# Edge picks as split bf16 products in a four-layer graph network, some of them amid the typed products, and one register load per attention phase

## The edit

The picks multiply bf16 instead of fp32. A value that needs more than bf16 is split into its bf16 rounding and the rest, and the two are accumulated in one PSUM bank; the source number is split by bits. The selection matrices are bf16. The picks of codes, target and tile number (24 matmuls of 440 columns) are made within the typed products, ahead of their fourth group of tiles. The other 52 picks (306 columns, four of them 196) follow the typed products, and the weights are turned behind them. ScalarE clears half of PSUM and VectorE the other half. VectorE copies the codes out of PSUM and makes its picks' operands in another order. `tile7` gets a buffer of its own. In attention `load_tiles` loads the tile numbers of all 32 units once, at the beginning of a phase, into registers of their own.

```diff
+            def pick(out_ap, values, sel, lo, n):
+                for j in range(4):
+                    for part_no, value in enumerate(values):
+                        last = pe.matmul(out_ap, value(j), sel[:, j, lo:lo + n],
+                                         start=(j == 0 and part_no == 0), stop=(j == 3 and part_no == len(values) - 1))
+                return last
...
+            def picks_by_tile():
+                pe.wait_ge(picks_ready, 1)
+                pick(bank(5, TU), chunks_of(code_parts), sel7, 0, TU)
+                pick(bank(6, TU), chunks_of(val_parts), sel7, 0, TU)
+                pick(bank(7, TU, 1), numbers, sel7, 0, TU).then_inc(picked, 1)
...
                 for i in range(GROUPS):
+                    if k == 0 and i == 3:
+                        picks_by_tile()
...
+            pe.wait_ge(picks_ready, 2)
+            pe.wait_ge(picks_kept, 1)
+            pe.wait_ge(typed_evac[0], 10 * GROUPS)
+            half = WUP // 2
+            for a in range(2):
+                pick(bank(a, half), chunks_of(val4_parts), sel4, a * half, half)
+            for a in range(2):
+                last = pick(bank(4 + a, half), chunks_of(src_parts, (1,)), sel4, a * half, half)
+            last.then_inc(picked, 1)
+            for a in range(2):
+                last = pick(bank(2 + a, half), chunks_of(src_parts, (0,)), sel4, a * half, half)
+            last.then_inc(picked, 1)
+            for a in range(2):
+                pick(bank(6 + a, half, 1), numbers, sel4, a * half, half)
+            for j in range(4):
+                last = pe.matmul(PS[0:1, 3584 + 310:3584 + 310 + WINS], onesb[0:ROWS, 0:1], sel_ge[:, j, 0:WINS], start=(j == 0), stop=(j == 3))
+            last.then_inc(rows_picked, 1)
+
             pe.wait_ge(loaded_w, 16 * 27)
-            pe.wait_ge(typed_evac[0], 10 * GROUPS)
+            pe.wait_ge(picks_kept, 2)
+            pe.wait_ge(low_kept, 1)
             for n in range(12):
                 pe.transpose(PS[:, n * P:(n + 1) * P], wraw[:, n, :], identf[:, :])
...
+            act.wait_ge(weights_ready, 2)
+            act.activation(PS[:, 0:2048], PS[:, 0:2048], ACT.Copy, scale=0.0).then_inc(banks_zero, 1)
...
+            dve.tensor_copy(code_cols[:, :], bank(5, TU)).then_inc(code_kept, 1)
...
-            dve.memset(PS[:, :], 0.0).then_inc(banks_zero, 1)
+            dve.memset(PS[:, 2048:], 0.0).then_inc(banks_zero, 1)
...
+            sum_regs = [pe.alloc_register(f"sum_reg{n}") for n in range(GP)]
+
+            def load_tiles(p):
+                if p >= 0:
+                    units = phase_units(p)
+                    pe.load(sum_regs[0:len(units)], tile7[0:1, units[0]:units[0] + len(units)])
...
-                n = len(units)
-                pe.load(regs[0:n], tile7[0:1, units[0]:units[0] + n])
                 pe.wait_ge(ones3, units[-1] + 1)
-                for u, reg in zip(units, regs):
-                    tile = pe.snap(reg, min_val=0, max_val=TILES - 1)
+                for u in units:
+                    tile = pe.snap(sum_regs[u - GP * p], min_val=0, max_val=TILES - 1)
...
             for p in range(PHASES):
                 more = p + 1 < PHASES
+                load_tiles(p - 1)
                 pe.wait_ge(operand_ready, operand_of(p, "carry_top"))
```

More of the change, by code:

```diff
@@ L138, in build @@
         onesf = sb("onesf", [P, P])
-        onesb = sb("onesb", [96, P], BF16)
+        onesb = sb("onesb", [P, P], BF16)
         count_i = sb("count_i", [P, WUP], I32)
@@ L156, in build @@
         i_tmp, e_cum = part(PER * 12, PER, I32, ROWS), part(PER * 13, PER, F32, ROWS)
-        sel7 = part(7168, 4 * TU, F32, ROWS).rearrange("p (j u) -> p j u", j=4)
-        sel4 = part(8928, 4 * WUP, F32, ROWS).rearrange("p (j u) -> p j u", j=4)
-        sel_ge = part(11840, 4 * WUP, F32, ROWS).rearrange("p (j u) -> p j u", j=4)
+        sel7 = part(7168, 2 * TU, BF16, ROWS).rearrange("p (j u) -> p j u", j=4)
+        sel4 = part(8928, 2 * WUP, BF16, ROWS).rearrange("p (j u) -> p j u", j=4)
+        sel_ge = part(11840, 2 * WUP, BF16, ROWS).rearrange("p (j u) -> p j u", j=4)
+        code_parts, val_parts, val4_parts, src_parts = (part(PER * q, PER, BF16, ROWS).rearrange("p (k e) -> p k e", k=2) for q in (11, 13, 7, 8))
+        chno_parts = sb("chno_parts", [ROWS, 2, 4], BF16)
         rel4, lo4, key4 = hT[:, 0:WUP], hT[:, WUP:2 * WUP], hT[:, 2 * WUP:3 * WUP]
@@ L240, in build @@
         w_row = wraw[0:1, :, :].rearrange("o k d -> o (k d)")
-        tile7 = w_row[:, 0:TU].bitcast(I32)
+        tile7 = sb("tile7", [1, TU], I32)[:, :]
         run_f, run_b = w_row[:, TU:TU + 450], w_row[:, TU + 450:TU + 900]
@@ L547, in _ @@
             typed(0)
+            act.wait_ge(picked, 3)
+            act.activation(lo4.rearrange("p (a u) -> p a u", a=2), PSB[:, 2:4, 0:WUP // 2], ACT.Copy).then_inc(low_kept, 1)
             act.wait_ge(weights_turned, 1)
             act.activation(wT[:, :, :].rearrange("p k d -> p (k d)"), PS[:, 0:12 * FEAT], ACT.Copy).then_inc(weights_ready, 1)
[L550 to L554, removed]
+            act.activation(w3a[:, :], bank(3, FEAT + 2 * HEADS), ACT.Copy).then_inc(weights_ready, 1)
+            act.wait_ge(weights_ready, 2)
+            act.activation(PS[:, 0:2048], PS[:, 0:2048], ACT.Copy, scale=0.0).then_inc(banks_zero, 1)
             def keep_window(w, b, i, tail):
@@ L742, in _, with chunks_of @@
             pe.matmul(bank(6, 1), onesf[0:ROWS, :], bad[0:ROWS, 0:1], start=True, stop=True).then_inc(bad_sum, 1)
+            def pick(out_ap, values, sel, lo, n):
[4 more added lines that the diff above has]
+                return last
+            def chunks_of(tile, part_nos=(0, 1)):
+                return [lambda j, k=k: tile[:, k, P * j:P * (j + 1)] for k in part_nos]
+            numbers = [lambda j, k=k: chno_parts[:, k, j:j + 1] for k in range(2)]
+            def picks_by_tile():
[3 more added lines that the diff above has]
+                pick(bank(7, TU, 1), numbers, sel7, 0, TU).then_inc(picked, 1)
             def typed(k, w):
@@ L753, in unit @@
                     if k == 0:
-                        last = pe.matmul(bank(u % 5), onesb[:, :], L0b_parts[:, 512 * half:512 * half + 512], start=False, stop=True)
+                        last = pe.matmul(bank(u % 5), onesb[0:96, :], L0b_parts[:, 512 * half:512 * half + 512], start=False, stop=True)
                     last.then_inc(typed_done[k], 1)
                 for i in range(GROUPS):
+                    if k == 0 and i == 3:
+                        picks_by_tile()
                     for j in range(GROUP):
@@ L805, in _ @@
-            pe.wait_ge(banks_zero, 1)
+            pe.transpose(PS[:, 1536:1536 + P], wraw[:, L3i, :], identf[:, :])
+            pe.matmul(PS[:, 1536 + P:1536 + P + 2 * HEADS], wraw[:, L3i, :], att[:, :], start=True, stop=True).then_inc(weights_turned, 1)
+            pe.wait_ge(banks_zero, 2)
             pe.wait_ge(rows_kept, 1)
@@ L1023, in turn_logits @@
                 pe.transpose(scratch(0, P), cur, identf[:, :]).then_inc(scratch_ready, 1)
-            pe.wait_ge(banks_zero, 2)
+            pe.wait_ge(banks_zero, 3)
             spreads(0)
@@ L1063, in _ @@
                 node_sums(p - 1, 5)
+            load_tiles(PHASES - 1)
             pe.wait_ge(scratch_read, step_of(PHASES - 1, "weights"))
@@ L1189, in _, with chunks, halved @@
             selected = [0]
-            select(sel7, TU, F7, N7, 0, 4)
+            per_chunk = [ROWS, 4, P]
+            chunk_no = chno[:, 0:4].unsqueeze(2).broadcast_to(per_chunk)
+            def chunks(tile):
+                return tile.rearrange("p (j e) -> p j e", j=4)
+            def halved(parts, value):
+                link(dve.tensor_copy(parts[:, 0, :], value))
+                return dve.tensor_tensor(parts[:, 1, :], value, parts[:, 0, :], ALU.subtract)
+            link(dve.tensor_copy(f_dst, l_dst))
@@ new lines, in _ @@
+            dve.tensor_copy(f_code, l_code)
+            link(dve.scalar_tensor_tensor(out=chunks(f_val), in0=chunk_no, scalar=float(P), in1=chunks(f_dst), op0=ALU.mult, op1=ALU.add))
+            halved(code_parts, f_code)
+            halved(val_parts, f_val)
+            halved(chno_parts, chno[:, 0:4])
+            select(sel7, TU, F7, N7, 0, 4)
+            dve.sem_inc(picks_ready, 1)
+            dve.scalar_tensor_tensor(out=chunks(f_val4), in0=chunk_no, scalar=float(WIN), in1=chunks(f_dst), op0=ALU.mult, op1=ALU.add)
@@ L1191, in _ @@
+            link(dve.tensor_single_scalar(i_tmp, l_code, TYPE_BITS, ALU.arith_shift_right))
+            link(dve.tensor_single_scalar(l_type, i_tmp, P - 1, ALU.bitwise_and))
+            link(dve.tensor_copy(src_parts[:, 0, :], l_type))
+            link(dve.tensor_single_scalar(l_type, i_tmp, 7, ALU.arith_shift_right))
+            dve.tensor_copy(src_parts[:, 1, :], l_type)
+            halved(val4_parts, f_val4)
             select(sel4, WUP, F4, N4, 0, 4)
             for j in range(4):
```

(39 more changed lines are left out.)

## What the kernel has to compute

```python
# typed layer (GRU at its end); another typed layer is the third
all_msgs = einsum('nh,thd->ntd', x, message_W) + message_b
messages = segment_sum(all_msgs[src, edge_type], dst)
# two mean convolutions
mean = segment_sum(h[src], dst) / max(degree, 1)
h = relu(mean @ Wl.T + bl + h @ Wr.T)
# attention, 4 heads of 32
e = leaky_relu(a_src[src] + a_dst[dst], 0.2)
alpha = softmax of e over the edges of one dst
out = segment_sum(h[src] * alpha, dst) + bias
```

## The kernel as it stood

| | before |
|---|---|
| time, median of 3 | 2495.04 us (2491.03 to 2497.47) |
| profiled execution: time, span | 2496.38 us, 2494.5 us |
| TensorE matmul busy, VectorE, ScalarE, GpSimd | 72%, 48%, 33%, 51% of the span |
| granted TensorE clock, mean | 0.664 |
| gathers from the typed table (two layers) | 880, of 951 ns |

### Profiler output for the unedited kernel

One profiled execution on the slowest core, in us unless ns is written; L12 is line 12 of the kernel. 1 busy time (PEld: TensorE's weight loads), 2 busy tenths in 40 slices (PEclk: granted clock), 3 DMA queues, 4 the chain that ended last, 5 costly groups with the idle time before them and its releaser, 6 DMA issues.

```text
span 2494.5 us, 30835 instructions
## 1 busy us (share of the span) xinstructions
PE 1797.5 (72%) x6492; PEld 1193.1 (48%) x6492; DVE 1187.8 (48%) x4900; ACT 816.3 (33%) x2587; POOL 1276.2 (51%) x1347
## 2 busy tenths in 40 slices
PE   7777776766679989997666666664237888887884
PEld 3334444444344444444344343333127777777784
DVE  4299988887263333320111111114245555656555
ACT  4144333333143223332000000000025666656765
POOL 1267777777400000004777777772577777766400
PEclk9888678788589999987555555555555555555555
DMA  7223333333402313214222222221332322322100
GB/s 230 76 89 99 90 100 89 95 95 94 151 0 82 137 69 158 111 79 174 53 53 53 52 53 53 52 53 34 97 88 72 88 72 71 82 67 66 35 1 26
DMA packets 77229, 201.84 MB, mean 81 GB/s; under 512 B 28114, under 2 KB 38411, under 8 KB 73748
## 3 DMA queue, kind: packets, MB, share of 16 engines
q0 software_dynamic: 42528, 87.58, 14.6%
q1 hardware_dynamic: 24532, 89.77, 9.6%
q10 hardware_dynamic: 10016, 22.65, 2.5%
HBM read 149.41 MB, written 50.49 MB: 80 GB/s over the span
## 4 chain that ended last, share of the span: by engine, by line
PE 44%; DVE 21%; DMA 13%; POOL 8%; issue 7%; ACT 7%; SPq 0%; DVEq 0%; ACTq 0%; POOLq 0%
DMA big<-typed_table,code_cols 12%; PE PS L912 10%; PE PS L999 9%; POOL big L498 5%; DVE big L1263 5%; PE PS L819 5%; ACT big L677 5%; PE PS L751 4%; DVE big L1261 3%; DVE big L1262 3%; PE PS L1000 3%; POOL big L513 2%; PE PS L812 2%; DVE big L1269 2%; PE PS L724 2%
## 5 line engine op out<-in xcount | busy, mean ns | idle before, releaser
L498 POOL DMA_INDIRECT big<-typed_table,code_cols x880 | 836.9, 951 | 855.7 <-DMA typed_table<-work 488.8
L819 PE MATMUL PS<-big 128*128 128x128 f32 x1760 | 545.3, 433 | 272.6 <-DMA big<-typed_table,code_cols 253.5
L819 PEld LDWEIGHTS PS<-big 128*128 128x128 f32 x1760 | 380.4, 282 | 444.9 <-issue 442.8
L513 POOL DMA_INDIRECT big<-gat_table,src_cols x440 | 429.5, 976 | 216.7 <-issue 102.7
L1269 DVE TENSOR_SCALAR big<-count_f,rel 128x128 f32<-128x128 f32 x880 | 187.2, 291 | 523.7 <-PE PS L819 523.7
L999 PE MATMUL PS<-big 128*128 128x128 f32 x880 | 342.1, 493 | 69.4 <-ACT big L677 46.5
L999 PEld LDWEIGHTS PS<-big 128*128 128x128 f32 x880 | 233.7, 326 | 89.7 <-issue 89.5
L812 PE MATMUL PS<-big 128*128 128x416 bf16 x611 | 197.3, 443 | 108.0 <-DVE big L1263 73.5
L1263 DVE TENSOR_SCALAR big<-count_h,hT 128x400 bf16<-128x400 f16 x611 | 226.6, 371 | 0.0
L564 ACT ACTIVATE big<-PS 128x416 uint16<-128x416 f32 x196 | 101.4, 517 | 318.2 <-PE PS L812 293.5
L677 ACT ACTIVATE big<-big,xT 128x32 f32<-128x32 f32 x896 | 192.4, 307 | 0.0
(11 more groups left out here) (357 smaller groups left out, 1910.6 us busy)
## 6 DMA issues: line engine op xcount, KB each, us to landing
big<-counts SPq DMA_DIRECT2D x12, 3328.0 KB, 10.4
typed_table<-work SPq DMA_DIRECT2D x50, 512.0 KB, 2.6
counts<-big ACTq DMA_DIRECT2D x49, 416.0 KB, 2.6
buf<-rel_rows SPq DMA_DIRECT2D x14, 1040.0 KB, 5.9
big<-typed_table,code_cols POOLq DMA_INDIRECT x880
big<-gat_table,src_cols POOLq DMA_INDIRECT x440
gat_table<-rows SPq DMA_DIRECT2D x5, 330.0 KB, 3.1
out_dram<-rows SPq DMA_DIRECT2D x4, 320.0 KB
```

What stands on the lines that cost most here:

```text
L498: pool.indirect_dma_start(g[:, u % SG, :], None, typed_table, bass.IndirectOffsetOnAxis(ap=code_cols[:, u:u + 1], axis=0)).then_inc(arrive ...
L513: pool.indirect_dma_start(gg[:, u % GR, :], None, gat_table, bass.IndirectOffsetOnAxis(ap=src_cols[:, u:u + 1], axis=0)).then_inc(arrived[ ...
L819: pe.matmul(PS[:, ds(tile * P, P)], g[:, b, :], one[:, u % SR, :], start=False, stop=True, skip_group_check=True).then_inc(sum_done[k], 1)
```

## Expected

GpSimd's gathers were taken to bound the first loop and TensorE to pace attention. Savings of 28 us in setup and first loop plus 30 us in attention made 58 us, giving 2437 us, range 2412 to 2462.

## Timing with the edit

Run time went down by 1.5%.

The changed kernel takes 2457.72 us (median; 2456.05 to 2459.22) against 2494.47 us before: a ratio of 0.9853, 95% interval 0.9836 to 0.987. That is 37 us less, where 58 were forecast; 2457.72 lies inside the range, near its upper end.

The account below looks back on a forecast made before the run.

Parts of the forecast that it names:

- 28 and 30: Savings forecast in us: 28 from the setup and first gather loop, 30 from attention's register loads over 13 phases.
- GpSimd sets the end of the first loop: First gather and sum loop: GpSimd's 127 gathers in 159 us, at a steady rate, set its end.
- Gathers start 16 us sooner, near 83 us: Setup: 24 picks within the typed products add some 4.5 us, last store lands near 82, gathers start near 83.
- The 12 us in which GpSimd stood still go too: Before the first loop: it begins near 94 us, before the sixteenth gather is out, so GpSimd's 12 us standstill goes.
- A gather stays at 1.25 us: First loop: gathers go at a steady rate, 1.25 us each.
- Third and fifth groups of attention, 1.6 and half of 1.45 us per phase: Attention: TensorE's idle times at these groups go, the fifth counted half for VectorE close behind: 1.6 + 0.7 us per phase.
- One large load shows in place of the first group's 0.5 us: Start of each attention phase: the one large load shows, replacing the first group's 0.5 us.
- The way to the other side: First-loop TensorE clock falls 0.8 to 0.5, costing 35 us; load exposed 3 us per phase; near 2505 us; slower: 0.03.

## Review

### Why the prediction was right in its direction and too high in its size

The main cause of the 37 us is two savings that add: the first gather and sum loop starts sooner, and TensorE waits for fewer register loads in attention. The setup of the change alone took 2476.6 us and the single load per phase alone 2472.6, against 2492.9 before: 16.3 and 20.3 us. Together, in the whole change, they brought 36.75. The forecast was 58 us, 28 and 30. Step by step:

**GpSimd sets the end of the first loop: held.** The loop was said to end as much sooner as its gathers do. The first gather went out at 85.65 in place of 99.59 us and the last at 644.07 in place of 662.27; the loop's end moved from 666.70 to 648.50 us, 18.2 us. After the change all gathers of the loop follow each other at 0.30 us, so nothing but their start and their own length counts. The forecast's 28 us were 16 of an earlier start and 12 of a wait; measured were 13.9 and 11.0, less 6.7 by which the gathers became longer.

**Gathers start 16 us sooner, near 83 us: 14 measured.** The 24 picks amid the typed products took 4.7 us, counted as 4.5. But the gathers were released by the last store of the typed table, issued at 80.0 us. It landed 4.7 us after its issue, where the median store takes 2.6 and the last one before the change took 3.0. In the four other runs with this setup it took 4.6 to 5.2 us, so this is no accident of one run; its cause stays open.

**The 12 us in which GpSimd stood still go too: held.** Before the change sixteen gathers filled the slots and GpSimd waited for the loop to free one. That wait, 11.4 us, is gone, as VectorE begins the loop at 93.73 us, where 94 had been worked out.

**A gather stays at 1.25 us (0.95 of its own and 0.30 to the next): this step failed.** The durations of the 440 gathers grew from 418.8 to 425.5 us, a loss of 6.7 us, nearly all of it before 160 us. Six gathers took about 1.8 us in place of 0.95, each of them beginning 0.23 us before a run of four fp32 one-hots of VectorE that lasts 0.86 us, and each longer by about that. With the four one-hots spread singly through the block no gather of that stretch took over 1.2 us. Nearly all gathers of the loop grew by a little instead, and it ended 4 us later. The Trainium skill's page "SBUF — State Buffer", section "Who interferes with whom", says that GpSimd and VectorE's two-port modes share one pair of ports, which the one that holds it keeps from the other for its whole instruction. The trace agrees with it only in part: each of the six grew by about the 0.86 us of the run, but the run is four instructions and the gather had begun first. No run here shows whether these one-hots use a two-port mode. And the same overlap mostly costs nothing. In the changed kernel 45 later runs of four begin 0.23 to 0.25 us into a gather that stays under 1.05 us. In the kernel before all 51 such runs do, as here:

```profile
141.35 0.94 POOL L498 DMA_INDIRECT big<-typed_table,code_cols  x1 [0.30 <-issue]
...
141.58 0.86 DVE L1269 TENSOR_SCALAR big<-count_f,rel 128x128 f32<-128x128 f32 x4
```

So the run of four is needed for the long gathers of this stretch and is not enough; what decides stays open.

**Third and fifth groups of attention, 1.6 and half of 1.45 us per phase: the first held, the half was too little.** Ahead of these two groups of sums TensorE had stood idle for their register loads. The third group's wait fell from 1.67 to 0.15 us. The fifth group's went altogether: VectorE, which was feared to stand close behind, did not take it back.

**One large load shows in place of the first group's 0.5 us: this step failed, and cost most.** The load of 32 registers at the start of a phase left TensorE idle for 1.50 us, and the first group still waited 0.43 us behind it. So a phase gained about 1.5 + 1.45 + 0.1 - 1.5 = 1.6 us of shown idle time, and fell from 45.3 to 43.6 us. The last phase, which has no spreads, grew by 1.4 us, and the 13 phases gave 19.4 us in the profile, not 30. Two runs show that it was the load. Moved behind the next two matmuls, it left no idle time in front of them, a phase took 42.9 us and the kernel 2450.8 us; but the first group then waited 1.30 us. With only four registers loaded there and the other 28 behind two later matmuls, that wait was 0.43 us again, and the kernel took 2443.8 us. The forecast had priced the load at the 0.5 us seen ahead of the first group, where one of four registers stood behind two matmuls. Of these 0.5 us 0.43 stayed with the load gone, so the trade in which the large load was to cost nothing extra gained 0.1 and cost 1.5. The 0.7 us per phase that the fifth group gave beyond its half made up for part of that, which was luck. A load of 32 is longer, and at the start of a phase nothing hid it.

**The way to the other side: it did not come.** The kernel would have become slower if TensorE's clock in the first loop had fallen so far that matmuls set the pace, and if the large load had shown 3 us in each phase. The granted clock did fall, from 0.80 to 0.72 between 131 and 290 us, but not to the 0.50 of attention, and the gathers still set the pace. The load showed 1.5 us. By the forecast's own terms, 35 us and 13 times 3 us above 2437, that case adds up to 2511 us and not to the 2505 it gave.

### What to carry to other kernels

When small waits on one engine are gathered into one, look at what that engine still has queued at the new place: here an exposed load of 1.50 us took back half of the 3 us that had been gained elsewhere in the phase. Placed behind work that was there anyway, with only the first four registers loaded first, it cost 1.0 us less per phase. When a stage is paced by one engine's instructions of fixed length, starting it sooner is worth the whole shift only if they keep that length beside the new neighbours: here 6.7 us were lost. Where the last store releases the stage, the landing time of that store counts (4.7 us here) and not the median (2.6).

### What the runs showed of the hardware

- A register load on TensorE's queue took longer with more registers: at the same place, 32 registers left 1.30 us of idle time and four left 0.43, which is also what stands there with no load at all. So 28 more registers cost at least 0.87 us there, by estimate some 0.03 us each.
- A gather of 128 rows that GpSimd issues took 0.94 us, and 1.80 in six cases, longer by the 0.86 us of a run of four fp32 one-hots of VectorE that began 0.23 us into it. These came in a steady rhythm, every 8.4 us, two of VectorE's blocks and six gathers, from 109 to 152 us. The same overlap left 45 later gathers of that loop and 51 of the kernel before at their usual length.
- The last of a row of equal stores landed 4.6 to 5.2 us after its issue in the five runs with the new setup, where the median store took 2.6 and the last one before the change 3.0.
